# Gamma of the first tile on VectorE, fewer identity products, and weight issues in another order

### What is the reference?

```python
def block(x):                      # x: 2048 x 1024 float32 per core
    h = layernorm(x)
    n = h * rsqrt(sum(h*h) + EPS) * gamma * 1024**0.5
    k, v, q, g = n @ wk, n @ wv, n @ wq, n @ wg
    a = sigmoid(n @ wa)
    s = scan(s_t = a_t * s_(t-1) + k_t * v_t)     # along the tokens
    x = x + (q * s * silu(g)) @ wo
    h = layernorm(x); p = h shifted by one token
    xr, xk = mu_r*h + (1-mu_r)*p, mu_k*h + (1-mu_k)*p
    return x + sigmoid(xr @ W_r.T) * (square(relu(xk @ W_k.T)) @ W_v.T)
```

### What does the change do?

TensorE does 105 identity products ahead of the first turn instead of 85, and behind it 20 and 8 instead of 45 and 12. The first turned tile is multiplied by gamma on VectorE in one instruction, like the others, between the statistics of the third and the fourth tile; ScalarE's `first_tile` is gone. GpSimd issues k and v of chunk 0 when the first x tile has landed, a behind the first root, and q and g behind the third root (k alone ahead of the first root, and v, a, q, g behind it, were the order before).

```diff
--- before.py
+++ after.py
@@ -233,10 +233,10 @@
 
         def first_unit():
 
-            idle_products(45)
+            idle_products(20)
             columns(0, 0, 0, 0, 128)
             turn(0, 1)
-            idle_products(12)
+            idle_products(8)
             columns(0, 0, 1, 0, 128)
             idle_products(8)
             turn(0, 2)
@@ -322,7 +322,7 @@
                         tokens_times(name, b, 2 * t + h, src, w, h * 512, (h + 1) * 512)
 
         pe.wait_ge(ident_p, 2)
-        idle_products(85)
+        idle_products(105)
         turn(0, 0)
         for b, c in UNITS:
             if (b, c) == (0, 0):
@@ -353,7 +353,7 @@
             ve.bn_aggr(mv[w][:, t, :], bst[w][:, t, :]).then_inc(agg[w], 1)
 
         def turned_tile(b, t):
-            if (b, t) == (0, 1):
+            if (b, t) == (0, 0):
                 ve.wait_ge(gam_in, 16)
             wait_full(ve, "t", b, t)
             ve.tensor_tensor(
@@ -424,8 +424,10 @@
             ve.tensor_tensor(rs[:, i % 4, :], bank("w", b, i)[:, :], rs[:, i % 4, :], OP.mult).then_inc(free_of("w", b, i), 1)
 
         ve.memset(xh2T[:, :, PAD - 1:PAD], 0.0).then_inc(ready_v, 1)
-        for t in range(NT):
+        for t in range(3):
             statistics(1, 0, t, xin)
+        turned_tile(0, 0)
+        statistics(1, 0, 3, xin)
         for t in range(1, NT):
             turned_tile(0, t)
         ve.wait_ge(mu_in, 16)
@@ -480,16 +482,6 @@
                 dst[:, n % 2, :], src[:, t, :], AF.Identity, bias=nmr[w][:, t:t + 1],
                 scale=rstd[w][:, t:t + 1]).then_inc(applied[w], 1)
 
-        def first_tile():
-
-            ac.wait_ge(gam_in, 16)
-            wait_full(ac, "t", 0, 0)
-            for kc in range(NCH):
-                ins = ac.activation(
-                    xhatT[:, 0, kc, :128], bank("t", 0, 0)[:, :].bitcast(BF16)[:, kc * 128:(kc + 1) * 128],
-                    AF.Copy, scale=gam[:, kc:kc + 1])
-            ins.then_inc(free_of("t", 0, 0), 1)
-
         def times_gamma(b):
             for s in range(2):
                 ac.wait_ge(turned[1][s], 16 * 2 * (b - 1))
@@ -534,9 +526,7 @@
         ac.dma_start(gam[:, :], gam_d[:, :]).then_inc(gam_in, 16)
         ac.dma_start(mu[:, :], mu_d[:, :]).then_inc(mu_in, 16)
         ac.preload_act_table_set("sigmoid_and_others")
-        apply(1, 0, 0, xin, xn)
-        first_tile()
-        for t in range(1, NT):
+        for t in range(NT):
             apply(1, 0, t, xin, xn)
         j = 0
         for b, c in UNITS:
@@ -611,11 +601,13 @@
         po.wait_ge(ready_p, 1)
         po.wait_ge(xin_in[0], 16)
         load_weights(0, 0)
+        load_weights(0, 1)
         root(1, 0, 0)
-        for m in range(1, 5):
-            load_weights(0, m)
+        load_weights(0, 2)
         root(1, 0, 1)
         root(1, 0, 2)
+        load_weights(0, 3)
+        load_weights(0, 4)
         root(1, 0, 3)
         for c in range(1, FIRST):
             for m in range(5):
```

### What does the profiler show before the change?

One profiled execution on the slowest core, in us unless ns is written; L12 is line 12 of the kernel. 1 busy time (PEld: TensorE's weight loads), 2 busy tenths in 40 slices (PEclk: granted clock), 3 DMA queues, 4 the chain that ended last, 5 costly groups with the idle time before them and its releaser, 6 DMA issues.

```text
span 522.5 us, 8187 instructions; the slowest of 8 cores (519.3 to 522.5 us)
## 1 busy us (share of the span) xinstructions
PE 512.5 (98%) x2630; PEld 247.0 (47%) x2630; DVE 268.3 (51%) x365; ACT 182.7 (35%) x281; POOL 194.4 (37%) x293
## 2 busy tenths in 40 slices
PE   6999899999999999999999999999999999999997
PEld 6844474444444444444444444444444444444443
DVE  3535754554436455674365767668644733641023
ACT  2422512231214614332513424263614624722310
POOL 3931431445232221331212434383245434435431
PEclk9999999999999999999999999999999999999999
DMA  7999425566874674462408369776335035011012
GB/s 184 154 171 225 97 61 100 121 97 148 157 127 99 181 181 123 121 187 56 162 40 203 60 122 198 141 159 148 60 146 178 2 121 201 3 80 80 2 70 92
DMA packets 46698, 63.46 MB, mean 121 GB/s; under 512 B 27968, under 2 KB 28224, under 8 KB 46656
## 3 DMA queue, kind: packets, MB, share of 16 engines
q1 hardware_dynamic: 36000, 44.05, 28.1%
q0 software_dynamic: 10368, 18.88, 23.4%
q10 hardware_dynamic: 288, 0.01, 0.0%
HBM read 60.83 MB, written 14.68 MB: 145 GB/s over the span
## 4 chain that ended last, share of the span: by engine, by line
PE 87%; DMA 8%; POOL 3%; issue 1%; DVE 1%; DVEq 0%; POOLq 0%; SPq 0%
PE pp L228 45%; PE pp L301 21%; PE pp L291 11%; PE pp L277 11%; DMA wA<-w_attn 5%; DMA xin<-x 3%; POOL wA L595 2%; POOL rstd L588 0%; DVE bst L351 0%; DVE xhatT L359 0%; POOL nmr L590 0%; PE pp L211 0%; DVE rs L462 0%; POOL vt L586 0%; DVE x L464 0%
## 5 line engine op out<-in xcount | busy, mean ns | idle before, releaser
L228 PE MATMUL pp<-xhatT,wA 128*128 128x512 bf16 (+2 forms) x1384 | 278.4, 363 | 1.6 <-DVE xhatT L359 1.6
L228 PEld LDWEIGHTS pp<-xhatT,wA 128*128 128x128 bf16 x1384 | 131.9, 98 | 146.0 <-issue 2.4
L634 POOL TENSOR_TENSOR y<-kk,sg 128x512 bf16<-128x512 f32 x32 | 42.8, 1338 | 98.8 <-DVE kk L393 98.8
L301 PE MATMUL pp<-wF_v,ksq 128*128 128x512 bf16 (+1 forms) x264 | 58.1, 373 | 0.0
L301 PE MATMUL pp<-wF_r,xr 128*128 128x512 bf16 x256 | 58.0, 379 | 0.0
L277 PE MATMUL pp<-wo,y 128*128 128x512 bf16 x256 | 55.9, 379 | 0.0
L291 PE MATMUL pp<-xk,wF_k 128*128 128x512 bf16 x256 | 55.9, 379 | 0.0
L424 DVE TENSOR_TENSOR rs<-pp,rs 128x512 f32<-128x512 f32 x30 | 20.5, 690 | 68.3 <-PE pp L301 68.3
L373 DVE TENSOR_TENSOR kk<-pp,kk 128x512 f32<-128x512 f32 x32 | 22.0, 689 | 56.2 <-ACT kk L505 28.9
L664 POOL TENSOR_TENSOR xf<-xf,rs 128x512 f32<-128x512 f32 x24 | 31.4, 1311 | 50.9 <-DVE rs L424 50.9
L385 DVE TENSOR_TENSOR_SCAN ss<-aa,carry,kk 128x512 f32<-128x512 f32 x24 | 30.8, 1284 | 29.0 <-ACT aa L512 26.9
(11 more groups left out here) (40 smaller groups left out, 349.6 us busy)
## 6 DMA issues: line engine op xcount, KB each, us to landing
wA<-w_attn POOLq DMA_DIRECT2D x40, 256.0 KB, 9.0
xin<-x SPq DMA_DIRECT2D x16, 512.0 KB, 5.4
x<-x SPq DMA_DIRECT2D x16, 512.0 KB, 4.2
out<-x SPq DMA_DIRECT2D x15, 512.0 KB, 3.0
xf<-out SPq DMA_DIRECT2D x12, 512.0 KB, 4.0
out<-xf SPq DMA_DIRECT2D x12, 512.0 KB, 2.8
wo<-w_out POOLq DMA_DIRECT2D x8, 256.0 KB, 5.7
wF_k<-w_ffn POOLq DMA_DIRECT2D x8, 256.0 KB, 4.9
```

Source lines behind the costliest of these rows:

```text
L228: ins = pe.matmul(bank(name, b, c)[:, lo:hi], wA[:, c, m, kc * 128:(kc + 1) * 128], xhatT[:, b % 2, kc, lo:hi], start=(kc == 0), stop=(kc ...
L301: ins = pe.matmul(bank(name, b, i)[:, :hi - lo], src[:, kc, t * 128:(t + 1) * 128], w[:, kc * D + lo: kc * D + hi], start=(kc == 0), stop= ...
L634: po.tensor_tensor(y2[:, y2_slot(b, c), :], kk[:, u % 2, :], sg[:, u % 2, :], OP.mult).then_inc(y2_done, 1)
```

### How long did it take before?

| | |
|---|---|
| time, median of 2 runs | 523.7 us (523.65 to 523.75) |
| profiled execution: time, span | 524.0 us, 522.5 us (core 5; all cores 519.3 to 522.5 us) |
| TensorE, VectorE, ScalarE, GpSimd busy | 98%, 51%, 35%, 37% |
| granted TensorE clock, mean by core | 0.995 to 1.000 |
| core 5, 45 identity products behind the first turn | 11.94 us, 2.67 us long |
| DMA share of the stretches 7-12, 12-20, 20-34, 34-48, 48-56, 56-62 us | 0.98, 1.02, 1.08, 1.07, 1.07, 0.32 |
| TensorE at the join of block 1, waited for `xhatT`: cores 0, 1, 3, 4, 5, 6, 7 | 0.6, 0.2, 0.5, 0.6, 1.6, 0.6, 1.4 us |

### What was expected?

TensorE was taken to bound the kernel (98% busy), with most of a 1.5 us gain at the start lost at the second block's join. 523.7 - 0.25 - 0.1 gave 523.3 us, range 522.3 to 524.1 us.

### What happened to the run time?

Change in run time: +0.28%.

The changed kernel is a little slower: 524.75 us (median of 19 runs) against 523.63 us for the kernel before (18 runs), ratio 1.0028 with a 95% interval of 1.0015 to 1.0041 (the medians alone give 1.0021). Executions disturbed on a whole die (one of the kernel before here, at 576.5 us) are left out of the ratios, means and counts in this document, but not of the medians. The profiled execution took 523.98 us, and its cores spanned 520.4 to 522.4 us.

The account below looks back on a forecast made before the run.

Parts of the forecast that it names:

- the time is decided at the join of the second block: Join of block 2: most of the first chunk's gain is lost there, waiting for block 1's last x tile.
- The wait of TensorE at the join: Join of the second block: TensorE arrives 1.5 us sooner and waits some 3 us.
- the change takes no byte from the stream: Weight stream: keeps the DMA engines busy from 7 us to 56 us; the change takes no byte from it.
- The deep queue that the prediction relied on: Weight stream: said to keep the DMA engines busy from 7 us to 56 us.
- a dry queue: Counter-case: q and g behind the third root leave the weight queue dry, x tile later, near 524.2 us; no chance given.
- the first chunk gains about 1.5 us: Start: first product 0.7 us sooner, second tile normalised near 12.2 us, identity fills some 0.3 us; in all about 1.5 us.
- some 0.35 us of the gain arrive: Join: gained are the 0.25 us VectorE had been late and 0.1 us, perhaps from v's earlier issue.
- gamma on VectorE is cheap: Start: VectorE does a whole tile in 1.23 us, where ScalarE spends 2.17 us scaling the first turned tile.

### Why the prediction missed

The main cause of the slowdown is that weights were issued later: q and g of chunk 0 stood behind the third root. So the queue ran nearly dry (for about 2 us at 0 to 82 GB/s on cores 3 and 5, shorter or shallower on the others, where a full queue gives about 160), and the whole stream of weights and x tiles behind them came 0.7 us or more later. That stream sets when the second block can join, and from the join to the end every core takes 458.6 to 458.7 us in both kernels. Moving only q and g of chunk 0 behind the third root, with all else as before, made the kernel slower by a factor of 1.0022 (1.0013 to 1.0031) and raised the mean span of a core by 1.3 us; the whole change, timed in the same way, raised it by 1.3 us. The changed kernel with its weight queue kept fed (q and g issued early again, and three pieces of chunk 1 ahead of the fourth root) took 524.27 us against 524.25 us before, ratio 1.0000 (0.9991 to 1.0009).

Point by point:

- *That the time is decided at the join of the second block, by the weight stream and not by the start.* Right. The last x tile was asked for at a mean of 49.8 us before and 50.5 us after; on other chips at 51.3 to 51.9 us in the profiled kernels with late q and g, and at 49.9 us in the fed one. In all ten profiled executions the mean span was 470.9 to 471.5 us more than that. The wait of TensorE at the join was put at some 3 us; it was 0.8 us before and 1.2 us after in the mean.
- *That the change takes no byte from the stream, so the stream ends when it did.* This is the step that failed. The bytes are the same, but the cores moved 1.14 MB each between 12 and 20 us instead of 1.25, since q was issued at 13.8 us instead of 10.2 and g behind it (means over the cores). The deep queue that the prediction relied on is there only from the issues of chunk 1 on. Ahead of q and g only k, v and a were queued, 0.79 MB, and core 5 had moved 0.77 MB of weights by 15.8 us, when its rate fell. The prediction named a dry queue as its strongest counter-case, at 524.2 us, and gave it too little weight; 524.75 us were measured.
- *That the first chunk gains about 1.5 us.* Wrong in size. On core 5, from which it was worked out, the first chunk's k was read from PSUM at 21.81 us instead of 22.50, 0.7 us sooner; on the mean of the cores 0.2 us sooner. The first product waited 1.0 to 1.6 us for the weights of k on six cores, against 0.6 to 1.2 us on four before. The prediction followed engines, on one core, and forgot to ask when k lands: in the kernel before, k's load had been issued at 5.4 us on core 4, and the product that needs it still waited until 13.21 us.
- *That some 0.35 us of the gain arrive.* Wrong in sign. With late weights the earlier start offsets nothing that the runs resolve: the whole change costs as much as q and g late alone. With a fed queue the time equals the one before, though the first chunk was later there (its k read at 22.5 us instead of 21.8, in the mean), so the start has room that costs nothing. What an earlier start brings with a fed queue was not measured.
- *That gamma on VectorE is cheap.* Its 1.22 us was right, but it stands ahead of the fourth tile's statistics, the fourth root waits for those, and GpSimd issues chunk 1 only behind that root: at 16.8 us instead of 16.0 with this part alone, for 0.4 us in the mean span (ratio 1.0009, 1.0000 to 1.0018). The prediction did not follow this chain, though the code shows it. The cost does not add to that of the late q and g: with the new order of issues alone chunk 1 came at 16.8 us, and in the whole change at 16.5 and 16.7 us, since the two late issues already stand ahead of the fourth root.

A second way of losing was not foreseen. A core whose stream is late can be overtaken by TensorE before the join. In the changed kernel, timed again and profiled on another chip, seven of eight cores waited for a weight between 52 and 59 us, up to 1.53 us; with the fed queue, on the same chip, none waited 0.2 us. On all eight TensorE still had to wait 0.76 to 1.47 us at the join, so these waits did not set it. But in the changed kernel with q and g issued early again, one core waited 2.17 us for a weight, had a granted clock of 0.60 behind it (mean of 56 to 60 us) and ended at 525.1 us, over 2 us above six of its fellows. Of the 21 executions of the changed kernel whose cores were recorded in the first measurement, 6 took over 526 us, and of the 17 of the kernel before beside them none; on the other chips the kernel before did so twice in 75, and the changed kernel, on one of them, three times in 8. That the slow ones are such cores was not traced.

Too few identity products is not the cause: with the old counts back the changed kernel was as slow (+1.4 us), and the fed kernel has the new counts and no loss. Whether they cost a few tenths that the earlier chunk 1 hides stays open, as the kernel before with a fed queue was not run.

### What carries over to other kernels?

Where one engine both issues transfers and computes, moving an issue behind a computation moves it behind all that this computation waits for; count how many bytes are queued in front of it, and how long they last at the queue's rate. A start that is made faster pays only as far as the stream that feeds the next meeting point can follow. Where a time is the slowest of eight cores, the mean span over all cores and executions had a standard error of about a tenth of a microsecond here, and showed differences that the median of the slowest cores leaves open. Parts of a change need not add up: here two of them held up the same issues.

### What did the runs show of the hardware?

- From the issue of q and g at 14.39 us on core 3 after the change to a full rate again passed over 3 us; between 15.75 and 18.0 us the rate was 0 to 82 GB/s, where a filled queue gives about 160, though q and g had been issued over 1 us before it fell. A queue that is topped up only as it empties is therefore already late. The Trainium skill, page "DMA: Bandwidth & Descriptors", section "Anatomy of one DMA — SWDGE (gpsimd) path", puts a fixed cost of about 2.0 us on each such transfer, most of it behind the last byte. The gap of this trace lies between the issue and the bytes, and is the longer one, so it is not that cost.
- With the clock low, fewer identity products move the half clock into real work. After the change core 3 waited 3.02 us for its first tile. TensorE's granted clock was 0.50, the lower level of 1.2 GHz, until past 17 us, and eight real products took 1.06 us instead of 0.61:

```profile
12.15 1.01 PE L211 MATMUL pp<-ident,xn 128*128 128x128 bf16 x8 [3.02 <-ACT xn L481]
12.96 2.34 PE L205 MATMUL pp<-ident 128*128 128x128 bf16 x20
15.09 1.06 PE L228 MATMUL pp<-xhatT,wA 128*128 128x128 bf16 x8
```

  In the kernel before, three cores waited 2.86 to 3.42 us there and fell to 0.50 as well, but had the full clock again by 15.5 us, within the 45 identity products and ahead of their first real ones. Core 3 before:

```profile
11.58 0.78 PE L211 MATMUL pp<-ident,xn 128*128 128x128 bf16 x8 [3.30 <-ACT xn L479]
12.15 4.18 PE L205 MATMUL pp<-ident 128*128 128x128 bf16 x45
16.17 0.61 PE L228 MATMUL pp<-xhatT,wA 128*128 128x128 bf16 x8
```

- The first x tile reaches the cores at different times: its statistics began between 4.68 and 6.98 us before, and between 4.93 and 7.44 us after. Which core is early changes between executions, so one core of two profiles is compared only after its own arrival is looked at.
